# Two stacked group-normalised convolutions on one core: in layer 0, GpSimd normalises 15 of 16 images instead of 14

### Which function is being tuned?

```python
def _gn(v, G=32, eps=1e-5):                       # group norm: 12 channels a group
    g = v.reshape(B_, G, C_ // G, H_, W_)
    m = jnp.mean(g, axis=(2, 3, 4), keepdims=True)
    s = jnp.var(g, axis=(2, 3, 4), keepdims=True)
    return ((g - m) / jnp.sqrt(s + eps)).reshape(v.shape)

# x: (32, 384, 56, 56) float32
# layer 0: x + pe, depthwise circular convolution over the 56 rows (56 taps), + bias
x = x + _L0_conv_ref(_gn(x), L0_conv_pe, L0_conv_weight, L0_conv_bias)
# layer 1: depthwise 3x3 convolution, padding 1
x = x + _L1_conv_ref(_gn(x), L1_conv_k)
```

### Which lines change?

In layer 0 GpSimd's loop runs over 15 images instead of 14, and ScalarE's over one instead of two. SHIFT, which holds the bias for ScalarE's images, is one column wide in layer 0 instead of two. Layer 1 keeps 14 and two images.

```diff
-POOL_IMAGES = 14
+POOL_IMAGES = (15, 14)
...
-        SHIFT = [[sb(f"SHIFT{l}_{k}", [128, NB - POOL_IMAGES]) for k in range(2)] for l in range(2)]
+        SHIFT = [[sb(f"SHIFT{l}_{k}", [128, NB - POOL_IMAGES[l]]) for k in range(2)] for l in range(2)]
...
 # ScalarE, normalise(l, u)
-                for b in range(POOL_IMAGES, NB):
+                for b in range(POOL_IMAGES[l], NB):
                     last = nc.scalar.activation(normalised(l, u)[:, :, b, :], X[u % NX][:, :, b, :], ACT.Identity,
-                                                bias=SHIFT[l][u % 2][:, b - POOL_IMAGES:b - POOL_IMAGES + 1],
+                                                bias=SHIFT[l][u % 2][:, b - POOL_IMAGES[l]:b - POOL_IMAGES[l] + 1],
                                                 scale=SCALE[l][u % 2][:, b:b + 1])
...
 # GpSimd, normalise(l, u)
-                nc.gpsimd.tensor_tensor(SHIFT[l][u % 2][:], NEG[l][u % 2][:, POOL_IMAGES:], SCALE[l][u % 2][:, POOL_IMAGES:],
+                nc.gpsimd.tensor_tensor(SHIFT[l][u % 2][:], NEG[l][u % 2][:, POOL_IMAGES[l]:], SCALE[l][u % 2][:, POOL_IMAGES[l]:],
                                         ALU.mult).then_inc(shift_ready[l], 1)
                 wait_buffer(pool, l, u)
-                for b in range(POOL_IMAGES):
+                for b in range(POOL_IMAGES[l]):
```

### What does the profiler show before the change?

One profiled execution on the slowest core, in us unless ns is written; L12 is line 12 of the kernel. 1 busy time (PEld: TensorE's weight loads), 2 busy tenths in 40 slices (PEclk: granted clock), 3 DMA queues, 4 the chain that ended last, 5 costly groups with the idle time before them and its releaser, 6 DMA issues.

```text
span 1322.9 us, 42045 instructions
## 1 busy us (share of the span) xinstructions
PE 1270.2 (96%) x14848; PEld 703.1 (53%) x14848; DVE 1128.6 (85%) x1892; ACT 1172.4 (89%) x4770; POOL 1105.0 (84%) x1929
## 2 busy tenths in 40 slices
PE   0689999999999999999999999999999999999998
PEld 0235555555555555555555555555555555555555
DVE  3579989988998988899898899889889989988853
ACT  5699999999999999999999999999999999999740
POOL 1499889889888988988888898898889889888842
PEclk9999999999999999999999999999999999999999
DMA  9529999999999999999999999999999999998533
GB/s 377 211 99 323 310 323 325 328 330 324 322 314 331 318 329 331 330 305 329 326 327 327 328 327 315 321 323 330 325 327 326 310 329 325 327 328 307 186 144 154
DMA packets 123362, 402.49 MB, mean 304 GB/s; under 512 B 15120, under 2 KB 16656, under 8 KB 123152
## 3 DMA queue, kind: packets, MB, share of 16 engines
q1 hardware_dynamic: 123056, 399.79, 86.4%
q10 hardware_dynamic: 96, 0.01, 0.0%
HBM read 220.65 MB, written 176.16 MB: 300 GB/s over the span
## 4 chain that ended last, share of the span: by engine, by line
PE 93%; POOL 3%; ACT 1%; DVE 1%; issue 1%; DMA 1%; ACTq 0%; SPq 0%; DVEq 0%; POOLq 0%
PE conv L355 24%; PE conv L376 23%; PE conv L347 22%; PE conv L363 19%; POOL XN L597 3%; PE sums L433 1%; DMA X<-x 1%; PE sums L400 0%; ACTq L544 0%; PE sums L411 0%; PE sums L393 0%; ACT SKIP L493 0%; ACT SKIP L490 0%; PE sums L391 0%; PE sums L408 0%
## 5 line engine op out<-in xcount | busy, mean ns | idle before, releaser
L597 POOL TENSOR_SCALAR XN<-X,NEG,SCALE 128x336 f32<-128x336 f32 x1792 | 1080.8, 621 | 26.3 <-PE conv L363 26.1
L376 PE MATMUL conv<-XN,W 64*57 64x448 f32 x3072 | 721.0, 542 | 21.7 <-POOL XN L597 18.1
L355 PE MATMUL conv<-XN,W 64*56 64x448 f32 x3072 | 734.1, 541 | 0.1
L347 PE MATMUL conv<-XN,W 64*56 64x448 f32 x3072 | 720.0, 540 | 1.9 <-POOL XN L597 1.7
L363 PE MATMUL conv<-XN,W 64*56 64x432 f32 x3072 | 706.9, 527 | 0.0
L301 DVE TENSOR_TENSOR X<-conv,X 128x896 f32<-128x896 f32 x384 | 415.3, 1081 | 88.0 <-PE conv L363 87.7
L493 ACT ACTIVATE SKIP<-X 128x336 bf16<-128x336 f32 x1024 | 477.8, 469 | 2.9 <-issue 2.9
L292 DVE TENSOR_TENSOR X<-conv,X 128x896 f32<-128x896 f32 (+1 forms) x512 | 424.1, 829 | 15.2 <-PE conv L376 15.0
L376 PEld LDWEIGHTS conv<-XN,W 64*57 64x57 f32 x3072 | 201.2, 128 | 176.2 <-issue 136.4
L363 PEld LDWEIGHTS conv<-XN,W 64*56 64x56 f32 x3072 | 214.3, 126 | 98.6 <-issue 58.0
L355 PEld LDWEIGHTS conv<-XN,W 64*56 64x56 f32 x3072 | 207.5, 126 | 95.6 <-PE conv L347 27.1
(11 more groups left out here) (40 smaller groups left out, 577.8 us busy)
## 6 DMA issues: line engine op xcount, KB each, us to landing
X<-x SPq DMA_DIRECT2D x384, 448.0 KB, 5.4
out<-X SPq DMA_DIRECT2D x384, 448.0 KB, 4.2
W<-w SPq DMA_DIRECT2D x32, 1008.0 KB, 8.5
W<-w SPq DMA_DIRECT2D x32, 348.0 KB, 6.1
GAIN<-X SPq DMA_DIRECT2D x64, 42.0 KB
W<-ROWS SPq DMA_DIRECT2D x120, 1.3 KB
W<-ROWS ACTq DMA_DIRECT2D x8, 1.3 KB
MARKS<-marks SPq DMA_DIRECT2D x1, 57.5 KB, 6.6
```

Source lines behind the costliest of these rows:

```text
L347: nc.tensor.matmul(conv1[q // 2 % 2][LIVE[s], q % 2, 0:N], W1[u // 2 % 2][PART[s], c, 1, :], normalised(1, u)[PART[s], c].rearrange("p b v ...
L355: nc.tensor.matmul(conv1[q // 2 % 2][LIVE[s], q % 2, 0:N], W1[u // 2 % 2][PART[1 - s], c, 2 - 2 * s, :], normalised(1, u)[PART[1 - s], c]. ...
L376: nc.tensor.matmul(conv0[WIDE[s], n % 3, 0:N], W0[u // 2 % 2][PART[s], c, 0:OUT], normalised(0, u)[PART[s], c].rearrange("p b v -> p (b v) ...
L597: last = nc.gpsimd.tensor_scalar(normalised(l, u)[:, :, b, :], X[u % NX][:, :, b, :], NEG[l][u % 2][:, b:b + 1], SCALE[l][u % 2][:, b:b + ...
```

### How long did it take before?

| What | Value |
|---|---|
| median of 3 runs | 1325.9 us (1325.75 to 1326.11) |
| the profiled execution's own time | 1324.68 us |
| its span in the trace | 1322.9 us |
| PE (TensorE) busy | 1270.2 us, 96% |
| ACT (ScalarE) busy | 1172.4 us, 89% |
| DVE (VectorE) busy | 1128.6 us, 85% |
| POOL (GpSimd) busy | 1105.0 us, 84% |
| chain that ended last | PE 93%, POOL 3%, ACT, DVE, DMA and issue 1% each |
| granted TensorE clock | 0.999 |

### What was expected?

TensorE was taken to set the pace, about 39 us per two units, with GpSimd's small gaps before deadlines deciding. 1325.9 + 6 + 1.2 gave about 1333, lowered to 1331.5 us for possible absorption; range 1325.5 to 1337.

### Faster or slower?

The kernel now needs 0.6% more time.

The changed kernel took 1334.0 us (median, 1333.94 to 1334.16), the kernel before 1326.0 us beside it: the ratio is 1.006 (95% interval 1.0043 to 1.0077), 8.0 us slower. The prediction was 1331.5 us in a range of 1325.5 to 1337.

The account below looks back on a forecast made before the run.

Parts of the forecast that it names:

- one image more fits the first unit's gap and misses the second unit's: GpSimd behind the layer-0 normalise: 0.60 us just fits 0.90 us idle in one unit, not 0.48 us in the other.
- the layer-1 normalise, which also starts late, is the same delay and not a second one: GpSimd, other unit of a group: layer-1 normalise about 0.12 us late, adding nothing to the product's 0.2 us.
- the product would be 0.2 us late in each of 32 groups, 6 us in all: TensorE's first layer-0 product behind the normalise ending at 632.76: some 0.2 us late, not made up, 32 x 0.2 = 6 us.
- small waits of TensorE on VectorE's adds would absorb part of it: TensorE's small waits on VectorE's adds may absorb part of the delay, so 1331.5 us was taken instead of about 1333.
- the start costs 1.2 us: First and third normalises of 14 images lie on the start's chain, each an image longer: 2 x 0.6 = 1.2 us.
- ScalarE's saved image returns little: ScalarE behind its layer-0 images already waits 0.68 us for VectorE's variance, so it would only wait longer there.
- The strongest way to the other side: Waits absorb the delay; ScalarE, relieved of 64 images, delivers statistics earlier: about 1322 us; faster by over 0.2% had chance 0.12.

### Why was the prediction right, and where its terms were off?

The changed kernel took 1334.0 us against 1326.0 us before, 8.0 us more, and 7.3 us more when it was measured again beside another run of the kernel before. The main cause, shown: once per group of two units TensorE's first layer-0 product comes late because it waits for GpSimd, and the whole group takes 0.22 to 0.27 us longer. A unit is 12 channels of 16 images; two units make a group, and the layer-0 normalise of each is what GpSimd was given more of. In the second unit of a group that product was due 8.86 us after GpSimd began the normalise. With 14 images GpSimd was done after 8.44 us, with 15 after 9.04 to 9.09 us. GpSimd itself begins when TensorE frees the buffer, so the next round begins late as well and nothing is made up. From each run's timelines in the middle of the kernel:

| Kernel | normalise of the second unit | start of it to the first product | two units | over before beside it |
|---|---|---|---|---|
| before | 8.45 us | 8.86 us | 38.77 us | |
| 15 images in first units alone | 8.44 us | 8.86 us | 38.78 us | 0.6 us |
| half of the 15th image on GpSimd | 8.90 us | 8.95 us | 38.85 us | 3.0 us |
| 15 images in second units alone | 9.04 us | 9.10 us | 38.99 us | 6.5 us |
| the change, and an extra image for ScalarE | 9.04 us | 9.10 us | 38.99 us | 7.9 us |
| the change, with 13 layer-1 images in second units | 9.04 us | 9.10 us | 39.00 us | 7.2 us |
| the change, repeated | 9.05 us | 9.10 us | 39.00 us | 7.3 us |
| the change, first measurement | 9.09 us | 9.14 us | 39.04 us | 8.0 us |

The total adds up in the traces. GpSimd's layer-0 shift near 99 us came 1.27 us later in the repeated run than before. From there to GpSimd's last layer-0 shift (1243.71 us before, 1251.15 us in the repeated run) another 6.17 us were lost, over 29 late products; together that is 7.4 us.

Point by point:

- That one image more fits the first unit's gap and misses the second unit's: right. With 15 images in first units alone the kernel took 0.6 us more (ratio 1.0005, interval 0.9996 to 1.0015), in second units alone 6.5 us more.
- That the layer-1 normalise, which also starts late, is the same delay and not a second one: right. With that normalise shortened by an image (7.84 us), so that it ended 0.64 us before its product, the kernel was still 7.2 us slower and two units took 39.00 us.
- That the product would be 0.2 us late in each of 32 groups, 6 us in all: the delay was too small and the number of groups behind the start too large. The two errors nearly cancel against the 6.17 us measured behind 99 us, and that is luck. The product was 0.28 us late in the first measurement and 0.24 us in the repeated one (9.14 and 9.10 against 8.86 us), in 29 groups. Two parts of the delay were left out: 0.05 to 0.06 us between the end of GpSimd's last image and the product, seen in every run where the product waited, and in the first measurement GpSimd ran 0.5% longer on the same work (8.49 instead of 8.44 us in layer 1, 9.09 instead of 9.04 us in layer 0).
- That small waits of TensorE on VectorE's adds would absorb part of it, for which 1.5 us were taken off the sum of 1333 us: wrong. The group grew by as much as the product came late (0.28 and 0.27 us, 0.24 and 0.23 us), so nothing was absorbed; the sum without this step, 7.2 us over before, was nearer to the measured 8.0 and 7.3 us than the 5.6 us that were forecast.
- That the start costs 1.2 us, an image of 0.6 us in each of the normalises of the first and third unit: right in size, not in where it comes from. Near 99 us the repeated run was 1.27 us behind the kernel before. With 15 images in first units alone, which has both of those images, it was 0.80 us behind there, and with 15 images in second units alone 0.38 us.
- That ScalarE's saved image returns little: right. With ScalarE given the image's work back, two units took 38.99 us, against 39.00 us without it. In the first unit of a group ScalarE waited 0.68 us for VectorE's variance behind its two images; in the changed kernel it waits 1.23 us behind its one image, so nearly all of the saved time goes into waiting:

```profile
616.27 0.22 ACT L519 ACTIVATE VAR<-VAR 128x16 f32<-128x16 f32 x1 [1.23 <-DVE VAR L276]
```

The strongest way to the other side, that the relieved ScalarE delivers statistics earlier and the kernel gets faster, did not show: no run with the relief was faster than the kernel before. Each figure of the start is from a single profiled execution, and how its loss divides between the single normalises stays open, as no run varied them one by one.

### What carries over to other kernels?

When two engines share work and each round of one starts on a release by the other, the price of moving a piece need not be its time; here it was the part that sticks out behind the deadline in each phase: measure, phase by phase, from the start of the work to the instruction that needs it, and compare both traces at that point. Phases that look alike can have different deadlines (0.7 and 0.4 us here), so average idle time (GpSimd was 84% busy) didn't say whether 0.6 us fit. A list of waits can be no measure of the loss: here it named GpSimd 31 times more in the phase that lost nothing, and nearly never in the one that lost the time.

### What did the runs show of the hardware?

- A GpSimd `tensor_scalar` on half an image isn't half as long: 481 ns for 128x168 against 621 ns for 128x336 on average. From these two sizes alone, as an estimate, 140 ns for 168 elements are 0.83 ns an element, and some 0.34 us are there whatever the size. The lengths of whole normalises differ as much: half an image added 0.46 us, a whole one 0.60 us. The Trainium skill, GPSIMD Engine Reference, Elementwise — side-by-side cycle accounting, names dispatch in two software steps per instruction, and for its shortest bodies (k of at most 2) 1.03 cycles an element; at the 1.2 GHz that its best-case example uses this is 0.86 ns, an estimate by that page. If `tensor_scalar` is such a body, the trace agrees with 0.83 ns.
- GpSimd's speed on the same instructions differed by 0.5% between executions, 8.49 us for 14 images in the first measurement of the changed kernel and 8.44 to 8.46 us in the other traces of this case. Behind a missed deadline this went into the group, 39.04 against 39.00 us; over 29 groups that is an estimated 1.2 us. With the gap of 0.41 us still there it would have cost nothing, by the same reading, which no run tested.
- A product that waits in one part of the array, while the other part goes on, leaves no mark in TensorE's busy share (96% before and after).
